# Where two parts of a Flamingo block end: last stores and their waits moved to SyncE, first weight splits moved into the expert part

## The edit

SyncE, and no longer GpSimd, makes the two stores of the last batch (`out` and `xn_rows`) and waits for them and for the earlier ones. VectorE instead of GpSimd makes `x2o` of the last batch, and the last `norm_2` stands behind `logits` and `affinity`. The low parts of the first three weight tiles are no longer made in the attention part (one after the moments, two after the rounds) but in the expert part, behind the conversion of the indices. At the end of the expert part SyncE waits for the scatters instead of GpSimd.

```diff
--- before.py
+++ after.py
@@ -674,6 +674,7 @@
         att_in, xres_in, vs_in = sem("att_in"), sem("xres_in"), [sem(f"vs_in{j}") for j in range(2)]
         rest_step, flag_step, soft_step = sem("rest_step"), sem("flag_step"), sem("soft_step")
         xn2_done, edges_set = sem("xn2_done"), sem("edges_set")
+        last_stored = sem("last_stored")
         even_set, gw_mean, gw_centred = sem("even_set"), sem("gw_mean"), sem("gw_centred")
         m_made, masked = sem("m_made"), [sem(f"masked{j}") for j in range(QC)]
         exp_done = [sem(f"exp_done{j}") for j in range(QC)]
@@ -789,6 +790,14 @@
                     for u in range(NRAW):
                         sp.dma_start(first.w_raw[u][:], wstream[u]).then_inc(first.w_in[u], 16)
                     sp.wait_ge(x_in, 16 * (B + 1))
+                    hold(x2o_done, QC * B)
+                    sp.dma_start(out[ds(B - 1, 1)].rearrange("o (c p) n -> p (o c) n", c=QC), x2o[:]).then_inc(last_stored, 16)
+                    hold(xn2_done, QC * B)
+                    sp.dma_start(xn_rows.rearrange("(b c p) n -> b p c n", b=B, c=QC)[ds(B - 1, 1)].rearrange("o p c n -> p (o c) n"),
+                                 xn2[:]).then_inc(last_stored, 16)
+                    sp.wait_ge(last_stored, 32)
+                    sp.wait_ge(out_stored, 16 * (B - 1))
+                    sp.wait_ge(rows_stored, 16 * (B - 1))
 
                 every_batch(start, body, end)
 
@@ -876,11 +885,6 @@
 
                 def end():
                     root(B - 1, 1, 2 * B)
-                    store_rows(B - 1)
-                    x2_out(B - 1, (B - 1) % 2)
-                    store_out(B - 1)
-                    pool.wait_ge(out_stored, 16 * B)
-                    pool.wait_ge(rows_stored, 16 * B)
 
                 every_batch(start, body, end)
 
@@ -1142,10 +1146,10 @@
 
                 SOFT = 4
 
-                def low_w(u):
-
-                    dve.wait_ge(first.whi_done, u + 1)
-                    nc.vector.tensor_tensor(first.w_lo[u][:], first.w_raw[u][:], first.w_hi[u][:], ALU.subtract).then_inc(first.wlo_done[u], 1)
+                def last_out(b, j):
+                    after(dve, out_stored, 16 * b)
+                    for c in range(QC):
+                        nc.vector.tensor_scalar(x2o[:, c], x2[:, c], flags_sb[:, j, 3, c:c + 1], None, ALU.add).then_inc(x2o_done, 1)
 
                 def start():
                     nc.vector.memset(flags_sb[:], 0.0).then_inc(rest_free, 1)
@@ -1230,13 +1234,11 @@
                     dve.wait_ge(rest_free, R_USES * b + R_Y + 3)
                     dve.nop(nofuse=True)
                     moments(b, 1, x2)
-                    low_w(0)
-                    norm_2(b)
+                    last_out(b, b % 2)
                     logits(b)
                     affinity(b, b % 2)
+                    norm_2(b)
                     rounds()
-                    low_w(1)
-                    low_w(2)
 
                 every_batch(start, body, end)
 
@@ -1526,6 +1528,7 @@
                 with sp.Fori(1, E) as e:
                     for u in range(NU):
                         load(e, u)
+                sp.wait_ge(scattered, 16 * RG * E)
 
             @block.gpsimd
             def _(pool):
@@ -1566,7 +1569,6 @@
                     gather(e + 1)
                     scatter(e)
                 scatter(E - 1)
-                pool.wait_ge(scattered, 16 * RG * E)
 
             @block.scalar
             def _(act):
@@ -1669,6 +1671,9 @@
                                         gains[0:RP, 1:2], None, ALU.mult).then_inc(gates_ready, 1)
                 nc.vector.tensor_copy(idx_t[:].rearrange("p e g -> p g e"),
                                       gu_ps[0][0:RP, 0:RG * E].rearrange("p (g e) -> p g e", g=RG)).then_inc(idx_ready, 1)
+                for u in range(LEAD):
+                    dve.wait_ge(whi_done, u + 1)
+                    nc.vector.tensor_tensor(w_lo[u][:], w_raw[u][:], w_hi[u][:], ALU.subtract).then_inc(wlo_done[u], 1)
                 split_x(0)
                 dve.wait_ge(gates_ready, 1)
                 expert(0, True, False)
```

## The program it belongs to

```python
x = x + tanh(g_xattn) * xattn(layernorm(x), ctx, mask)      # 16 heads, rope on q and k
xn = layernorm(x)
affinity = softmax(xn @ gate_w.T).transpose(0, 2, 1)        # (B, E, S)
gating, idx = top_k(affinity, 56)
x_in = xn[bidx, idx]                                        # (B, E, 56, D)
h = silu(x_in @ w_gate.T) * (x_in @ w_up.T)                 # per expert, width 2048
y = h @ w_down.T
out = x + tanh(g_ffn) * zeros.at[bidx, idx].add(gating[..., None] * y)
```

## The kernel as it stood

| | value |
|---|---|
| time, median of 3 runs | 1763.57 us (1762.45 to 1764.12) |
| the profiled execution's own time, its span | 1764.77 us, 1762.9 us |
| TensorE busy | 1698.4 us, 96% of the span |
| VectorE busy | 1038.8 us, 59% |
| ScalarE busy | 836.5 us, 47% |
| GpSimd busy | 226.1 us, 13% |
| mean granted clock of TensorE | 0.982 of full speed |
| TensorE at the start of the expert part | first matmul at 783.83 us of the span |

### Its profile

How to read it: one execution, slowest core, us unless ns; L and a number is a source line. 1 busy time by engine, 2 the same in 40 slices (tenths; PEclk the granted TensorE clock), 3 DMA queues, 4 the chain that set the end, 5 groups by cost and what they waited for, 6 DMA issues and landing times.

```text
span 1762.9 us, 28630 instructions
## 1 busy us (share of the span) xinstructions
PE 1698.4 (96%) x10510; PEld 1515.9 (86%) x10510; DVE 1038.8 (59%) x1779; ACT 836.5 (47%) x1491; POOL 226.1 (13%) x307
## 2 busy tenths in 40 slices
PE   7999999999999999939999999999999999999996
PEld 7999998778877887628999999999999999999995
DVE  6666667888899889744535435445354354453541
ACT  3323225877888788714424334344244343443431
POOL 0000001232233123120002002020020020100101
PEclk9999999999999999969999999999999999999998
DMA  7644546756666666224335335344353353443431
GB/s 257 231 185 195 202 148 220 199 157 178 187 179 167 174 180 182 69 94 140 110 106 150 108 107 149 107 125 131 107 138 106 107 149 110 117 136 108 128 96 21
DMA packets 76797, 253.85 MB, mean 144 GB/s; under 512 B 11136, under 2 KB 11136, under 8 KB 75424
## 3 DMA queue, kind: packets, MB, share of 16 engines
q1 hardware_dynamic: 64704, 218.48, 38.6%
q0 software_dynamic: 12000, 34.14, 8.2%
HBM read 189.14 MB, written 52.43 MB: 137 GB/s over the span
## 4 chain that ended last, share of the span: by engine, by line
PE 54%; POOL 0%; DMA 0%; issue 0%; DVE 0%; DVEq 0%; ACT 0%; POOLq 0%
PE gu_ps L1702 12%; PE gu_ps L1701 12%; PE gu_ps L1700 12%; PE y_ps L1717 6%; PE y_ps L1719 6%; PE y_ps L1718 6%; PE y_ps L1727 1%; PE gu_ps L1686 1%; DMA xg<-xn_rows,both_i 0%; POOL out L1559 0%; POOL xg L1550 0%; DVE y_sb L1636 0%; DVEq L1508 0%; DVE xs_lo L1631 0%; PE gu_ps L1755 0%
## 5 line engine op out<-in xcount | busy, mean ns | idle before, releaser
L1702 PE MATMUL gu_ps<-xs_hi,ws_lo 128*128 128x448 f32 x1024 | 373.1, 364 | 0.0
L1700 PE MATMUL gu_ps<-xs_hi,ws_hi 128*128 128x448 f32 x1024 | 371.7, 363 | 1.4 <-DVE xs_lo L1631 1.4
L1701 PE MATMUL gu_ps<-xs_lo,ws_hi 128*128 128x448 f32 x1024 | 372.1, 363 | 0.0
L1626 DVE TENSOR_TENSOR ws_lo<-w_raw,ws_hi 128x1024 fp32r<-128x1024 f32 x189 | 231.6, 1225 | 182.9 <-ACT ws_hi L1578 182.5
L1578 ACT ACTIVATE ws_hi<-w_raw 128x1024 fp32r<-128x1024 f32 x189 | 198.5, 1050 | 151.3 <-PE y_ps L1719 151.3
L915 ACT ACTIVATE sm<-sm,least 112x752 f32<-112x752 f32 x256 | 233.9, 922 | 4.9 <-DVE least L1031 4.8
L1031 DVE CUSTOM_DVE_ANT_0 sm<-m_ps,mq 112x752 f32<-112x752 f32 x256 | 229.5, 933 | 3.6 <-PE m_ps L1350 2.0
L1366 PE MATMUL t_ps<-cst,sm 112*128 112x112 f32 x1536 | 216.9, 264 | 4.2 <-ACT e_t L922 1.7
L1366 PEld LDWEIGHTS t_ps<-cst,sm 112*128 112x128 f32 x1536 | 176.4, 142 | 44.1 <-issue 27.7
L1701 PEld LDWEIGHTS gu_ps<-xs_lo,ws_hi 128*128 128x128 f32 x1024 | 193.0, 188 | 14.3
L1700 PEld LDWEIGHTS gu_ps<-xs_hi,ws_hi 128*128 128x128 f32 x1024 | 192.8, 188 | 14.3 <-issue 1.7
(11 more groups left out here) (167 smaller groups left out, 2426.2 us busy)
## 6 DMA issues: line engine op xcount, KB each, us to landing
w_raw<-wstream SPq DMA_DIRECT2D x192, 512.0 KB, 3.5
ks<-k_split SPq DMA_DIRECT2D x192, 192.0 KB, 3.4
k_split<-k_split SPq DMA_DIRECT2D x32, 768.0 KB, 3.3
v_rows<-v_out SPq DMA_DIRECT2D x16, 768.0 KB, 5.0
vs<-v_rows SPq DMA_DIRECT2D x16, 768.0 KB, 6.3
c_raw<-ctxT SPq DMA_DIRECT2D x7, 1504.0 KB, 10.1
qs<-q_hi POOLq DMA_DIRECT2D x64, 112.0 KB, 3.1
mq_raw<-maskq SPq DMA_DIRECT2D x7, 656.2 KB, 6.8
```

Source lines behind the costliest of these rows:

```text
L1626: nc.vector.tensor_tensor(w_lo[s][:], w_raw[s][:], w_hi[s][:], ALU.subtract).then_inc(wlo_done[s], 1)
L1700: nc.tensor.matmul(o, w_hi[s][:, w], xs_hi[:, c], start=(c == 0), stop=False)
L1701: nc.tensor.matmul(o, w_hi[s][:, w], xs_lo[:, c], start=False, stop=False)
L1702: mm = nc.tensor.matmul(o, w_lo[s][:, w], xs_hi[:, c], start=False, stop=(c == DC - 1))
```

## On the chip

Change in run time: -0.25%.

The changed kernel took 1759.23 us in the median (1757.37 to 1759.88, 9 runs), the kernel before 1763.94 us beside it (1761.16 to 1764.81, 9 runs). The ratio is 0.9975, with a 95% interval from 0.9966 to 0.9983: faster by 0.25%, about 4.4 us, and somewhere between 3 and 6 us. The profiled execution took 1758.61 us, its span is 1756.8 us.

A forecast was written before the change was run, and what follows sets the result against it. The prediction took VectorE's chain to bound the border between the parts and the last scatter the end. It summed 3.7 us at the border and 2.8 us at the end to 6.5 us, giving 1757.1 us, range 1753.5 to 1761.0 us.

The forecast's parts named there:

- 3.7 us at the border: Between attention and expert part: saving from the moved norm, x2o off GpSimd and two low parts off the path, 3.7 us.
- 2.8 us at the end of the program: After the last scatter: GpSimd leaves its block some 3.5 us earlier, beside the landing, or nothing is won; 2.8 us taken.
- VectorE's chain bounds the border: Between the parts TensorE idles 14.19 us while VectorE runs the last batch's rest; what VectorE's chain loses comes off the total.
- The 0.77 us: At the border: TensorE's first matmul of the next part came 0.77 us after the attention part's low parts ended.
- the norm moved behind the logits: Last batch: normalised rows (1.00 us) go between affinity and rounds, filling a gap of 0.75 us; about 0.7 us saved.
- x2o taken off GpSimd: Last batch: GpSimd's 3.14 us of x2o, beside which small VectorE operations ran longer, go; estimated saving 0.6 us.
- two low parts: End of the attention part: two low parts leave the path before TensorE's first matmul of the next part, saving 2.35 us.
- low parts in the expert part are free: Expert part's start: three low parts of 1.19 us each fit into a wait of about 10 us and cost nothing.
- strongest way to the other side: Low parts delay GpSimd's first gathers by 3.6 us, end rest fixed, SyncE's wait adds a microsecond: about 1764.5 us.

The follow-up runs named there:

- the border alone: The changed kernel with GpSimd, not SyncE, again waiting for the scatters at the end of the expert part; 1761.21 us, ratio to the kernel before 0.9983.

## Looking back

### Why the prediction was right on the whole and wrong on the border

The prediction was 1757.1 us, from 3.7 us at the border between the attention and the expert part and 2.8 us at the end of the program. The measured time is 1759.23 us, a gain of 4.4 us by the ratio. The direction and the rest at the end were right; at the border what comes off ahead of TensorE's first matmul was undersized (3.7 us for 5.05 us), and the cost of the low parts in their new place, priced at nothing, was 2.96 us. The two errors have opposite signs and partly cancel, which is luck; the second outweighs the first and is the main reason why the gain fell short.

**Main cause of the gain: GpSimd no longer waits where a part ends.** The engines of this program leave a part together, and GpSimd was late in every kernel in which its last instruction was a wait for its own DMAs. At the end of the program, with nothing changed but who waits for the scatters, the kernel took 1760.71 us, ratio 0.9984 (0.9975 to 0.9993), and the span ended 6.7 us behind the last scatter's issue instead of 9.4 us. The prediction had 2.8 us for this; the traces with the end alone changed and with the whole change show 2.7 and 3.1 us, and 2.75 us counted from the last bytes. The mechanism, that GpSimd can leave while the last scatter lands, held as far as the rows show. That the number fits so well is luck, as 2.8 us was taken between 3.5 us and nothing. By the traces this is the larger part of the gain; the times do not order the two (the end alone 0.9984, the border alone 0.9983). The border adds 2.1 us at the last gather's issue, and with the low parts kept in the attention part it still adds 1.7 us. There too GpSimd had to be released: with the low parts alone moved and GpSimd still waiting, the first matmul came 20.06 us behind the aggregate of the moments, with the whole change 16.05 us, before 21.10 us.

**Wrong: that VectorE's chain bounds the border.** A low part is VectorE's subtraction that makes the low half of a split weight tile. The prediction read TensorE's first matmul, 0.77 us behind the last low part of the attention part, as the border following VectorE. It was following GpSimd: in the three traces of kernels in which GpSimd waits for its stores the first matmul lies 11.53, 11.56 and 11.58 us behind the end of GpSimd's last store issue, though VectorE ends 10.8 us behind it in two of them and 8.5 us in the third. With the low parts alone moved away, VectorE was done 3.1 us ahead of the first matmul, and the kernel became slower, 1765.45 us, ratio 1.0015 (1.0006 to 1.0024). With the low parts moved and SyncE making the same waits, the matmul came 0.3 us behind VectorE and the kernel took 1762.96 us. The 0.77 us was the hint: where VectorE does close the part, the distance is 0.3 us, and the other 0.47 us were GpSimd's. The wrong bound cost the forecast only those 0.47 us, because the same change takes the stores and waits off GpSimd.

**Too small: what VectorE's chain loses.** The prediction had 0.7 us for the norm moved behind the logits, 0.6 us for x2o taken off GpSimd, 2.35 us for two low parts, 3.7 us in all. The first matmul came 5.05 us earlier. Read from the rows, not from runs of their own, the norm gave 0.9 us, x2o (the residual's rows for `out`) 0.7 us and the two low parts 2.3 us, near enough. Left out were 0.7 us on the root that GpSimd takes of the variance (its first operation took 0.95 us while a low part ran on VectorE, 0.21 us beside x2o, and 0.21 us too in the kernel with the low parts alone moved, where nothing of this size ran beside it) and the 0.47 us above.

**Wrong: that low parts in the expert part are free.** The expert part begins with four indirect gathers that GpSimd issues, and the prediction saw three low parts fit into VectorE's idle time and priced them at nothing, though it named their disturbing the gathers as its strongest way to the other side. They did fit, and VectorE was idle long enough. But GpSimd was not: its first gather was issued beside them and took 4.00 us instead of 1.04 us, ending 0.94 us behind the last low part; undisturbed, a first gather took 1.04 to 1.08 us and a later one of the same expert 0.92 to 0.94 us. Five kernels that differ in where VectorE makes the three low parts settle this (the last gather's issue is taken at its end):

| | first gather | last gather issued, from the aggregate | ratio to before |
|---|---|---|---|
| kernel before | 1.04 us | 27.50 us | 1 |
| changed kernel | 4.00 us | 25.41 us | 0.9975 (0.9966 to 0.9983) |
| changed, low parts back behind the rounds | 1.07 us | 25.81 us | 0.9978 (0.9969 to 0.9987) |
| changed, low parts only when the first gather has landed | 1.08 us | 22.93 us | 0.9960 (0.9947 to 0.9974) |
| before, low parts alone moved | 3.97 us | 29.38 us | 1.0015 (1.0006 to 1.0024) |

The kernel before had a sign of this in its own trace. In six of its eight experts a gather begins within a single low part:

```profile
949.30 1.23 DVE L1626 TENSOR_TENSOR ws_lo<-w_raw,ws_hi 128x1024 fp32r<-128x1024 f32 x1 [0.32 <-ACT ws_hi L1578]
949.61 1.75 POOL L1550 DMA_INDIRECT xg<-xn_rows,both_i  x1 [0.30 <-issue]
```

Such a gather took 1.75 to 1.77 us, where the next one took 0.93 us, and ended 0.82 to 0.84 us behind the low part; one that began 0.29 us ahead of a low part (at 797.54 us) kept its 0.93 us. So a gather that begins within a low part is held until it ends. There it cost nothing, as nothing waited for those gathers; at the border the chain does.

So of the 5.05 us at the first matmul 2.96 us were given back by the first gather, and 2.1 us were left where 3.7 us were forecast. The move of the low parts, the part of the change that looked best on VectorE's row, is worth 0.4 us at the last gather and nothing that the times resolve (0.9975 against 0.9978). Together with 2.7 to 3.1 us at the end that makes 4.8 to 5.2 us, inside the measured 3 to 6 us.

The Trainium skill states the rule, in "SBUF — State Buffer", section "SBUF: two separate sides": VectorE and GpSimd share a pair of SBUF ports as an exclusive lock, and a VectorE operation with two SBUF inputs holds it against a GpSimd operation that reads SBUF. The traces agree as far as they go: beside the low part, which reads two SBUF tensors, GpSimd's operation takes 0.95 us and ends 0.08 us behind it, and x2o, which reads one, leaves it at 0.21 us. The gather reads its indices from SBUF; that it was held by this lock no run here shows, only that it was held while the low parts ran. The same page, in "A bandwidth-pool intuition that's wrong", has a GpSimd DMA beside a VectorE `tensor_copy` blocked until VectorE's end and about 115 ns more; here, beside subtractions, the gather's record ended 0.94 us behind the last low part, and for this case the measurement decides.

**A trap in the two traces.** Compared trace by trace the change looks larger, 1762.9 to 1756.8 us, or 6.1 us. In the profiled execution of the kernel before the last two gathers landed late: TensorE's turning of the rows waited 2.02 us for them, and ScalarE's first rounding of the turned rows (`xs_hi`) came 4.7 us behind the end of the last gather's issue (790.23 to 794.93 us); in the changed kernel, and in five of the six other kernels, this was 3.3 to 3.6 us. The end of the last gather's issue, which such a landing doesn't touch, moved by 2.1 us and not by the 3.4 us of `xs_hi`, and 2.1 us plus the end's share is what the times show.

**Left open.** What GpSimd does between its wait and the end of a part isn't in the rows. With its wait, the last bytes landed about 9 us ahead of the first matmul at the border and 6 us ahead of the end of the span. With SyncE waiting for the scatters they still landed 3.25 us ahead of the end. And in the four traces in which the first gather began within the first of three low parts, it was held until the third had ended; the fourth gather of the kernel in which the low parts wait, which began within the first of them too, ended 0.79 us behind that first one, while the second was running. Why the one is held through three low parts and the other through one is open.

### What to carry to other kernels

Where parts end together, look whether GpSimd's last instruction is a wait for its own DMAs, compare the distance from its last issue to the next part's first instruction, and try SyncE for the waiting: here the moved wait gave 2.8 us at the first matmul of the next part, where GpSimd closed the part, and about 3 us at the end. Before work is moved into an engine's idle time, look at what its neighbour does there: three VectorE subtractions in a row beside GpSimd's first gather cost the chain 2.96 us here, and started once that gather had landed they left it at 1.08 us. The trace before can show it: look there for the same instruction beside the same neighbour, and whether it is longer. And be slow to name the engine that closes a part: where it was VectorE the next part began 0.3 us behind its last instruction, and a gap of 0.77 us was a sign that another engine was later.

### What the runs showed of the hardware that was not expected

GpSimd leaves a part late if it waits at its end: 11.53 to 11.58 us from the end of its last store issue to the next part's first matmul, though the store had landed some 2.4 us behind that issue, against 8.80 us with SyncE waiting, where VectorE closed the part. At the end of the program the rest behind the last scatter's issue was 9.3 to 9.5 us with its wait and 6.3 to 7.0 us without; behind the last bytes it was 6.0 us and 3.25 us. An indirect gather issued beside three VectorE subtractions of 128x1024 in SBUF, back to back for 3.49 us, took 4.00 us instead of 1.04 us (3.97, 3.97 and 4.00 us in three other kernels).
